# Attention over graphs: score products on 64-row tiles with dense keys, projection one slot later, slots unrolled

**Profiler page.** How to read it: one execution, slowest core, us unless ns; L and a number is a source line. 1 busy time by engine, 2 the same in 40 slices (tenths; PEclk the granted TensorE clock), 3 DMA queues, 4 the chain that set the end, 5 groups by cost and what they waited for, 6 DMA issues and landing times.

```text
span 1292.6 us, 29893 instructions
## 1 busy us (share of the span) xinstructions
PE 1254.1 (97%) x9222; PEld 1208.3 (93%) x9222; DVE 1076.8 (83%) x3539; ACT 913.9 (71%) x2885; POOL 457.0 (35%) x647
## 2 busy tenths in 40 slices
PE   4999999999999999999999999999999999999995
PEld 3999999999999999999999999999999999999994
DVE  5788888888888888888888888888888888888885
ACT  3777677677677777777767767767767777776773
POOL 1233333333333333333333333333333333333332
PEclk9999999999999999999999999999999999999998
DMA  4011111111111111111111111111111111111100
GB/s 125 21 39 46 44 38 42 47 38 38 51 38 38 51 38 38 51 38 38 50 39 38 46 43 38 44 45 38 42 47 38 38 51 38 38 47 42 39 26 25
DMA packets 58258, 55.24 MB, mean 43 GB/s; under 512 B 23808, under 2 KB 58240, under 8 KB 58240
## 3 DMA queue, kind: packets, MB, share of 16 engines
q1 hardware_dynamic: 58240, 55.01, 14.2%
HBM read 29.82 MB, written 25.17 MB: 43 GB/s over the span
## 4 chain that ended last, share of the span: by engine, by line
PE 77%; ACT 14%; DVE 7%; issue 1%; DMA 1%; SPq 0%; POOL 0%; POOLq 0%; ACTq 0%; DVEq 0%
PE o_ps L464 8%; PE pc_ps L489 6%; PE b_ps L466 6%; PE b_ps L465 6%; PE b_ps L464 6%; DVE ctx_lo L437 6%; PE o_ps L466 5%; PE o_ps L465 5%; ACT ctx_hi L324 5%; ACT k_hi L302 5%; ACT probs L286 4%; PE a_ps L464 4%; PE sc_ps L465 4%; PE a_ps L466 4%; PE sc_ps L466 4%; PE sc_ps L464 4%
## 5 line engine op out<-in xcount | busy, mean ns | idle before, releaser
L312 ACT CAST pt_hi<-pc_ps 128x512 fp32r<-128x512 f32 (+1 forms) x256 | 110.1, 483 | 308.9 <-PE pc_ps L489 308.9
L286 ACT ACTIVATE probs<-neg_scores,neg_max 128x128 f32<-128x128 f32 x768 | 302.4, 396 | 7.6 <-DVE neg_max L368 1.0
L266 POOL TENSOR_TENSOR probs<-probs,prob_inv 128x768 f32<-128x768 f32 x128 | 188.4, 1472 | 322.2 <-DVE prob_inv L442 322.2
L368 DVE CUSTOM_DVE_ANT_0 neg_scores<-sc_ps,edge_bias 128x128 f32<-128x128 f32 x768 | 172.5, 287 | 17.0 <-PE sc_ps L466 15.0
L244 POOL TENSOR_TENSOR x_bf<-x_in,out_bias 128x384 f32<-128x384 f32 x128 | 128.7, 1006 | 143.2 <-DVE resid L398 125.7
L437 DVE TENSOR_TENSOR ctx_lo<-pc_ps,ctx_hi 64x384 fp32r<-64x384 f32 x256 | 141.7, 553 | 26.6 <-ACT ctx_hi L324 24.9
L464 PE MATMUL o_ps<-wf_hi,ctx_hi 128*128 128x384 f32 x384 | 143.6, 374 | 9.1 <-DVE ctx_lo L437 5.2
L257 POOL TENSOR_SCALAR var_eps<-mean_var 128x1 f32<-128x1 f32 x128 | 28.4, 222 | 345.2 <-DVE mean_var L424 345.2
L286 ACT ACTIVATION_READ_ACCUMULATOR probs<-neg_scores,neg_max 128x1 f32 x768 | 145.2, 189 | 0.0
L464 PE MATMUL b_ps<-wv_hi,xt_hi 128*128 128x384 f32 x384 | 140.9, 367 | 0.7 <-DVE k_lo L385 0.7
L413 DVE TENSOR_TENSOR pt_lo<-pc_ps,pt_hi 128x512 fp32r<-128x512 f32 (+1 forms) x256 | 130.9, 553 | 0.5 <-ACT pt_hi L312 0.5
(11 more groups left out here) (101 smaller groups left out, 4103.9 us busy)
## 6 DMA issues: line engine op xcount, KB each, us to landing
x_in<-in_x_dram SPq DMA_DIRECT2D x128, 192.0 KB, 2.4
out_dram<-normed SPq DMA_DIRECT2D x128, 192.0 KB, 1.9
adj_in<-in_adj_dram SPq DMA_DIRECT2D x128, 16.0 KB, 2.0
stage_q<-in_L_gnn_Wq_dram SPq DMA_DIRECT2D x1, 576.0 KB, 4.0
stage_k<-in_L_gnn_Wk_dram SPq DMA_DIRECT2D x1, 576.0 KB, 5.1
stage_v<-in_L_gnn_Wv_dram SPq DMA_DIRECT2D x1, 576.0 KB, 6.3
stage_f<-in_L_gnn_Wf_dram SPq DMA_DIRECT2D x1, 576.0 KB, 7.3
bf_row<-in_L_gnn_bf_dram SPq DMA_DIRECT2D x1, 192.0 KB, 7.2
```

The costliest lines, as they stand in the source:

```text
L266: nc.gpsimd.tensor_tensor(p, p, r, ALU.mult).then_inc(probs_done, 1)
L286: last = nc.scalar.activation(probs[:, s.half(0), cols], neg_scores[:, cols], ACT.Exp, scale=-1.0, bias=neg_max[:, s.half(0), h:h + 1], ac ...
L312: nc.scalar.copy(pt_hi[:, cols], pc_ps[:, cols]).then_inc(pt_hi_done[part], 1)
L368: last = nc.vector.tensor_tensor_reduce(out=neg_scores[:, cols], in0=sc_ps[:, cols], in1=edge_bias[:, s.half(0), :], scale=-1.0, scalar=FL ...
```

**Timings so far.**

- time, median of 3 runs: 1294.64 us (1294.15 to 1295.05)
- span of the profiled execution: 1292.6 us
- PE busy: 1254.1 us, 97%
- DVE busy: 1076.8 us, 83%
- ACT busy: 913.9 us, 71%
- POOL busy: 457.0 us, 35%
- from one slot's transposes of the probabilities (start at 706.22 us) to the next slot's (715.96 us): 9.74 us
- PE waits for ctx_lo ahead of the projection, weight loads (PEld), in all: 49.6 us, 127 times
- ACT waits for the transposed probabilities, in all: 308.9 us, 128 times

**Computes.**

```python
q = heads(x @ Wq + bq); k = heads(x @ Wk + bk); v = heads(x @ Wv + bv)      # 6 heads of 64
scores = einsum("bhqd,bhkd->bhqk", q, k) / sqrt(64)
probs = softmax(scores + where(adj, 0.0, -9e15)[:, None], axis=-1)
ctx = einsum("bhqk,bhkd->bhqd", probs, v)
y = x + ctx @ Wf + bf
out = (y - mean(y)) / sqrt(var(y) + 1e-5)
```

**Change tried.** The keys are kept dense (`k_hi`, `k_lo` of the same shape as the queries), written by one instruction in place of two on ScalarE and on VectorE (`qk_lo`), and their zero fill is gone. The scores of each head are made by products over 64 rows and 128 columns; the two heads of a chunk lie on the two halves of the rows and alternate, and write to two PSUM banks. VectorE waits once for all scores. The projection of a graph moves by one slot, and stands between the transposes of the probabilities and the query/key products; the residual sum on VectorE moves behind the low parts of the transposed probabilities. The loop of four slots becomes a plain list of all slots, and the extra waits of the loop form go. Core of the diff:

```diff
-        k_hi = sb("k_hi", [128, 2, CH, GROUP, 2 * TOK], F32R)
-        k_lo = sb("k_lo", [128, 2, CH, GROUP, 2 * TOK], F32R)
+        k_hi = sb("k_hi", [128, 2, CH, GROUP * TOK], F32R)
+        k_lo = sb("k_lo", [128, 2, CH, GROUP * TOK], F32R)
...
@@ ScalarE, qk_hi @@
-                if w == "q":
-                    nc.scalar.activation(q_hi[:, par, c, :], src, ACT.Identity,
-                                         bias=b_col["q"][:, c:c + 1]).then_inc(qk_hi_done[i], 1)
-                else:
-                    for h in range(2):
-                        rows = slice(HEAD * h, HEAD * (h + 1))
-                        last = nc.scalar.activation(
-                            k_hi[rows, par, c, :, h * TOK:(h + 1) * TOK],
-                            src[rows, :].rearrange("p (g t) -> p g t", g=GROUP), ACT.Identity,
-                            bias=b_col["k"][rows, c:c + 1])
-                    last.then_inc(qk_hi_done[i], 1)
+                hi = {"q": q_hi, "k": k_hi}[w]
+                nc.scalar.activation(hi[:, par, c, :], src, ACT.Identity,
+                                     bias=b_col[w][:, c:c + 1]).then_inc(qk_hi_done[i], 1)
...
@@ VectorE, masked_max @@
+                    at = (h % 2) * 512 + p * TOK
                     last = nc.vector.tensor_tensor_reduce(
-                        out=neg_scores[:, cols], in0=sc_ps[:, cols], in1=edge_bias[:, s.half(0), :], scale=-1.0,
+                        out=neg_scores[:, cols], in0=sc_ps[:, at:at + TOK], in1=edge_bias[:, s.half(0), :], scale=-1.0,
...
@@ VectorE, slot @@
-                if s.has(-2):
-                    h = s.half(0)
-                    dve.wait_ge(proj_done, s.at(-1))
-                    dve.wait_ge(x_bf_done, s.at(-1))
-                    nc.vector.tensor_tensor(resid[:, h, :], o_ps[:, 0:HID], x_bf[:, (s.j - 2) % RING, :],
-                                            ALU.add).then_inc(resid_done, 1)
-                if s.has(0):
-                    long_met(dve, s, keys_zeroed, 1)
                     if s.after(1):
                         dve.wait_ge(exp_done, s.at(0))
-                    dve.wait_ge(scores_done[0], s.at(1))
+                    dve.wait_ge(scores_done, s.at(1))
                     masked_max(s, 0)
                     masked_max(s, 1)
-                    long_met(dve, s, keys_zeroed, 1)
-                    dve.wait_ge(scores_done[1], s.at(1))
                     masked_max(s, 2)
                 if s.has(-1):
...
                 if s.has(-2):
                     h = s.half(0)
+                    dve.wait_ge(proj_done, s.at(-1))
+                    dve.wait_ge(x_bf_done, s.at(-1))
+                    nc.vector.tensor_tensor(resid[:, h, :], o_ps[:, 0:HID], x_bf[:, (s.j - 2) % RING, :],
+                                            ALU.add).then_inc(resid_done, 1)
...
@@ TensorE, scores @@
                 for p in range(CH):
-                    last = product(sc_ps[:, p * 256:(p + 1) * 256],
-                                   [(q_hi[:, par, p, here], q_lo[:, par, p, here],
-                                     k_hi[:, par, p, s.half(0), :], k_lo[:, par, p, s.half(0), :])])
-                    if p >= 1:
-                        last.then_inc(scores_done[p - 1], 1)
+                    for i, (q, k) in enumerate(((q_hi, k_hi), (q_lo, k_hi), (q_hi, k_lo))):
+                        for h in range(2):
+                            rows = slice(HEAD * h, HEAD * (h + 1))
+                            last = nc.tensor.matmul(sc_ps[:, h * 512 + p * TOK:h * 512 + (p + 1) * TOK],
+                                                    q[rows, par, p, here], k[rows, par, p, here],
+                                                    start=(i == 0), stop=(i == 2))
+                last.then_inc(scores_done, 1)
...
@@ TensorE, projection @@
-                pe.wait_ge(ctx_lo_done, s.at(0))
-                if s.after(2):
-                    pe.wait_ge(resid_done, s.at(-1))
+                pe.wait_ge(ctx_lo_done, s.at(-1))
+                if s.after(3):
+                    pe.wait_ge(resid_done, s.at(-2))
...
@@ TensorE, slot @@
                     scores(s)
                 if s.has(-1):
                     transposed_probs(s)
+                if s.has(-2):
+                    projection(s)
                 if s.qk():
                     qk_products(s, 0)
                     qk_products(s, 1)
...
                 if s.has(1):
                     values(s)
-                if s.has(-1):
-                    projection(s)
-
-            slots(pe, slot, near=range(-1, 8), turns=((RING, 1),))
+            for s in SLOTS:
+                slot(s)
```

More of the change, by code:

```diff
@@ L31, with __init__ @@
 FIRST, LAST = -5, GRAPHS + 2
-LOOP_FROM, LOOP_TO = RING, GRAPHS - 2 * RING
 QK_CHUNKS = ((("q", 0), ("k", 0), ("q", 1)), (("k", 1), ("q", 2), ("k", 2)))
 class Slot:
-    def __init__(self, n, j, near, turns):
-        self.n, self.j, self.near, self.turns = n, j, near, turns
+    def __init__(self, n):
+        self.n, self.j = n, n % RING
     def at(self, d):
-        return self.n + d if self.near is None else self.near[self.j + d]
+        return self.n + d
     def turn(self, d, ring):
-        if self.turns is None:
-            return 16 * ((self.n + d) // ring) + 16
-        return self.turns[ring, (self.j + d) // ring]
+        return 16 * ((self.n + d) // ring) + 16
     def has(self, d):
-        return self.near is not None or 0 <= self.n + d < GRAPHS
+        return 0 <= self.n + d < GRAPHS
     def after(self, d):
-        return self.near is not None or self.n >= d
+        return self.n >= d
     def qk(self):
-        return self.near is not None or -2 <= self.n < GRAPHS - 2
+        return -2 <= self.n < GRAPHS - 2
     def half(self, d):
@@ L71, in parity @@
         return (self.j + d) % 4 // 2
[L74 to L92, removed]
+SLOTS = tuple(Slot(n) for n in range(FIRST, LAST))
 def build(nc, x, adj, Wq, bq, Wk, bk, Wv, bv, Wf, bf, out):
@@ L161, in build @@
         ident_zeroed, ident_made, consts_made = sem("ident_zeroed"), sem("ident_made"), sem("consts_made")
-        keys_zeroed = sem("keys_zeroed")
         q_scaled = sem("q_scaled")
@@ L170, in build @@
         stored = [sem(f"stored{j}") for j in range(2)]
-        scores_done = [sem(f"scores_done{i}") for i in range(2)]
+        scores_done = sem("scores_done")
         pt_done = [sem(f"pt_done{i}") for i in range(2)]
@@ L209, in slot @@
                     if s.after(-1):
-                        long_met(sp, s, x_loaded[jx], 16)
                         sp.wait_ge(xt_done, s.at(2))
@@ L215, in slot @@
                     if s.after(0):
-                        long_met(sp, s, adj_loaded[s.j], 16)
                         sp.wait_ge(edges_done, s.at(1))
@@ L219, in slot @@
                 if s.has(-2):
-                    long_met(sp, s, stored[s.half(0)], 16)
                     sp.wait_ge(normed_done, s.at(-1))
                     sp.dma_start(out[s.at(-2)], normed[:, s.half(0), :]).then_inc(stored[s.half(0)], 16)
-            slots(sp, slot, near=range(-2, 9))
+            for s in SLOTS:
+                slot(s)
             for j in range(2):
@@ L246, in slot @@
                     ja = (s.j + 1) % RING
-                    long_met(pool, s, adj_loaded[ja], 16)
                     pool.wait_ge(adj_loaded[ja], s.turn(1, RING))
@@ L254, in slot @@
                     h = s.half(0)
-                    long_met(pool, s, mean_done, 1)
                     pool.wait_ge(mean_done, s.at(-1))
@@ L266, in slot @@
                     nc.gpsimd.tensor_tensor(p, p, r, ALU.mult).then_inc(probs_done, 1)
-            slots(pool, slot, near=range(-1, 6), turns=((RING, 0), (RING, 1)))
+            for s in SLOTS:
+                slot(s)
         @block.scalar
@@ L336, in slot @@
                     nc.scalar.copy(v_hi[:, s.half(1), :], b_ps[:, 0:HID]).then_inc(v_hi_done, 1)
-            slots(act, slot, near=range(0, 9))
+            for s in SLOTS:
+                slot(s)
         @block.vector
@@ L342, in _ @@
             pc3 = pc_ps[:, 0:CH * 256].rearrange("p (c n) -> p c n", c=CH)
[L343 to L348, removed]
             dve.wait_ge(w_loaded["q"], 16)
@@ L377, in qk_lo @@
                 dve.wait_ge(qk_hi_done[i], s.at(3))
[L378 to L389, removed]
+                hi, lo = {"q": (q_hi, q_lo), "k": (k_hi, k_lo)}[w]
+                nc.vector.scalar_tensor_tensor(out=lo[:, par, c, :], in0=src, scalar=b_col[w][:, c:c + 1],
+                                               in1=hi[:, par, c, :].bitcast(F32), op0=ALU.add,
+                                               op1=ALU.subtract).then_inc(qk_lo_done[i], 1)
             def slot(s):
@@ L455, in slot @@
                                             v_hi[:, s.half(1), :].bitcast(F32), ALU.subtract).then_inc(v_lo_done, 1)
-            slots(dve, slot, near=range(-1, 9), turns=((2, -2), (2, -1)))
+            for s in SLOTS:
+                slot(s)
         @block.tensor
@@ L550, in _ @@
```

(1 more changed line is left out.)

**Effect.** About level: a run takes 0.27% more time than it did.

The changed kernel takes 1298.55 us, the kernel before 1294.68 us on the same chips: a ratio of 1.0027 with a 95% interval of 1.0016 to 1.0037. It is slower by about a quarter of a per cent; forecast were 1314 us.

The account below looks back on a forecast made before the run. TensorE bounded the kernel before; after the move a loop through the projection would: 9.76 us plus about 0.14 makes 9.90 a slot, 0.16 more, 20 us over 128 slots. Expected 1314 us, between 1282 and 1365.

Parts of the forecast that it names:

- the wait for ctx_lo would go: At the projection's weight load: its 0.38 us wait goes by using the previous slot's ctx_lo, at most 49 us over 128 slots.
- a loop sets the slot: From the transposes over projection, ScalarE, VectorE and GpSimd to the next transposes: 9.90 us, 0.16 over the old slot.
- release and restart: At the loop's close, before the next transposes may start: about 0.14 us on top of the summed 9.76.
- the first term: From transposes' start to the second query/key product's end: 2.95 us becomes 4.51 with 1.56 us of projection ahead.
- The 0.90: On ScalarE, two exponentials between the chunk's instruction and the start of ctx_hi: 0.90 us (700.42 to 701.32).
- every second slot would wait for the last key chunk: At the scores of every second slot: the later last key chunk adds a little if the scores don't shrink.
- about a microsecond: At the kernel's start and end: unrolling and the missing zero fill move them by about a microsecond.
- the score products would cost the same, half, or more: On TensorE, 1.07 us a slot: same one by one, half if heads overlap, more if short products or shape changes cost.
- The strongest way to faster: The loop closes under 9.36 us through fewer ScalarE and VectorE collisions, giving 1246 us; chance of faster overall 0.23.

**Why the prediction was wrong.**

The changed kernel is a quarter of a per cent slower because two costs together take back a little more than the removed wait gave. The wait for ctx_lo, the low part of the context, had cost TensorE an estimated 0.3 us a slot. First, the short score products bring pauses where TensorE goes from products over 128 rows to products over 64 rows and back, some 0.25 us a slot. With the projection and the residual sum put back, and everything else of the change kept, TensorE made 97% of the chain of work that ended last and still took 9.69 us a slot, against 9.74 before: 1289.75 us, half a per cent less than the kernel before (ratio 0.9951). Second, the move of the projection puts its 1.66 us between the transposes of the probabilities and the query and key products; key chunks come later, and in 63 slots the scores wait for k_lo, the low part of a key chunk, which makes those slots 9.87 us and not 9.71. That is some 10 us in all, and the changed kernel (1298.55 us, ratio 1.0027) is 9 to 10 us slower than with the projection put back.

Neither cost is the cause alone. With the move kept and nine full-row score products on the dense keys, the kernel took 1296.02 us, only 2.5 us less, since the paths through the moved projection then hold the slot at 9.65 and 9.88 us in turn. With both costs out, TensorE's stretches come to an estimated 9.45 us a slot; that kernel was not run.

Point by point:

- That the wait for ctx_lo would go: right. The weight load of the projection waited in 127 slots before and waits once now. But the forecast gave this to the move. With the projection back in its place it waits in 3 slots, and in 127 with the plain list of slots alone, so dense keys do it without the move: ctx_lo comes earlier when a key chunk is one instruction on ScalarE and VectorE. The move bought nothing that the rest of the change hadn't. The forecast's 0.38 us a slot, given as the most, is idle time of the weight load; in TensorE's stretches the wait was worth about 0.3.
- That a loop sets the slot, from the transposes over the moved projection, ScalarE's exponentials, VectorE and GpSimd to the next transposes: not shown for the changed kernel. There the probabilities are ready at 706.89 us and the transposes start at 706.94, but they start 0.21 us after the last score products, as they do where the probabilities come 1.6 us early (the projection put back). Path and TensorE end together, at 9.71 us. The loop shows where the pauses are gone (9.65 us, with a wait for the probabilities in 64 slots) and with padded keys: the move on those, with 128-row score products and the list of slots, took 1403.85 us (8.2% more than the kernel before), with slots of 10.39 and 10.83 us. Dense keys shorten these two to 9.65 and 9.88 on products of the same shape.
- The size of this loop: wrong, and this is the step that failed. The forecast summed 9.76 us and 0.14 for release and restart, 9.90, or 0.16 more than the old slot of 9.74. The same path in the changed kernel is 697.25 to 706.94, 9.69 us, no longer than the old slot. Term by term: to the end of the second query/key product 4.57 us (forecast 4.51); from the start of the chunk's instruction to the exponentials 0.38 (forecast 0.47, an instruction's full duration, where the next one starts before it ends); two exponentials to the start of ctx_hi 0.77 (forecast 0.90); ctx_hi to the end of the scaling 3.88 (forecast 3.88); releases 0.04 and 0.05 (forecast 0.14 with a restart, part of which shows in the first term). The first term is 0.06 too short, the rest 0.27 too long. The Trainium skill, page "ScalarE: Activation LUTs", section "What ACT_TABLE_LOAD costs", says that back-to-back ACTIVATEs overlap by about 93 ns; the trace agrees for the chunk and the exponential behind it (start 701.86 us and 0.47 long, the next at 702.24, 0.09 before its end). The 0.90 was read in a slot of the kernel before whose second chunk was a key in two half-height instructions; the exponential behind them did not overlap (699.93 and 0.47 long, the next at 700.42), and ctx_hi followed the second exponential by 0.50 us (700.82 to 701.32), where it takes 0.39 in the other kind of slot. Why was not tried. That other kind, in the same trace, had the shorter terms, 0.37 behind the chunk that starts at 709.35 and 0.78 to ctx_hi:

```profile
709.72 0.39 ACT L286 ACTIVATE probs<-neg_scores,neg_max 128x128 f32<-128x128 f32 x1
...
710.50 0.95 ACT L324 CAST ctx_hi<-pc_ps 64x384 fp32r<-64x384 f32 x2
```

- That every second slot would wait for the last key chunk and "add a little": right, and this is what the move costs in the end, 0.16 us in those slots, 9.87 against 9.71. So "slower" came out by luck in part: the term that the forecast rested on, at the 9.69 us that it measured, would have made the slot 0.05 us shorter than the old one. The mean slot, 9.79, is 0.11 below the forecast 9.90, which is 14 us over 128 slots. The plain list of slots brought 3 us alone (1292.17 us), more than the "about a microsecond" of the forecast. 1314 - 14 - 3 = 1297; measured were 1298.55.
- That the score products would cost the same, half, or more: left open in the forecast, which held that it would not matter. The products themselves cost the same: from the first to the last start the eighteen short ones take 0.95 us (705.79 to 706.74), the nine long ones took 0.95. To this come the pauses at the change of tile shape: 0.27 us from the last value product to the scores where 0.17 is the pace, 0.20 from the last score products to the transposes where it was 0.12, and 0.06 in the transposes. With the projection moved the loops lie close behind them, and taking them away brings only 2.5 us. With it back, they are what is left.
- The strongest way to faster, the loop closing in under 9.36 us and 1246 us in all: the loop closed in 9.69, and TensorE's own slot with the pauses would have been 9.69 too.

**What to carry to other kernels.**

A wait that one engine shows could here be taken away from the side of the engine that was late (ScalarE and VectorE, one instruction for two); moving the waiter instead put its work into other paths. Before moving a stage, follow each path from the place where it goes to the next point that the same engine waits for, and compare it with the slack there: 1.02 us of slack on the way to the probabilities stood against 1.66 us of projection, and dense keys just made up the difference. When such a path is summed from a trace, take distances between starts, not durations (0.09 us here), and read each term in every kind of slot: the slot with two-piece keys gave 0.90 us for a term that is 0.77 with whole ones, as it was in the other kind of slot. And when one cost is taken away and little comes back, a second may lie just behind it; only a run without either tells what both are worth.

**What the runs showed of the hardware.**

The two heads do run at the same time, and it brings nothing here. Groups of products by line, operation and shape (busy us, mean ns of one):

```profile
L424 PE MATMUL sc_ps<-k_lo,q_hi 64*128 64x128 f32 x768 | 105.4, 271 | 0.0
L424 PE MATMUL sc_ps<-k_hi,q_lo 64*128 64x128 f32 x768 | 105.4, 271 | 0.0
```

768 products of 271 ns would be 208 us one by one; the busy time is 105.4, so two are always under way together, as the pairs in the timeline show (0.27 or 0.28 us for two). But pairs start 0.11 us apart (705.96, 706.07), which is the pace of one 256-column full-row product before (0.12). The granted clock is 1.00 in this stretch, the level of 2.4 GHz, as it was before. Full-row products of 384 columns start 0.17 to 0.18 us apart and those of 256 columns 0.12, so that 128 columns more cost an estimated 0.06 us. Something other than the columns sets the pace of the pairs. Their weight loads start 0.11 us apart too (705.79, 705.90, 706.01), but no run tells whether it is these or the short fp32r products. The Trainium skill, page "TensorEngine Tiling (Array Packing)", section "Theoretical Speedup", gives up to 2x for a contraction of 64 rows or fewer; the trace shows the overlap but no gain, and the measurement decides for this shape.

The change of tile shape is not free: the weight load of the scores idles 0.25 us a slot without a releaser (32.4 us in 128 slots with the projection back), and with the projection moved full-row products in the same place start 0.10 us sooner. The Trainium skill, page "TensorEngine Tiling (Array Packing)", section "Key Properties", says that changing the tiling mode drains TensorE; the trace agrees in that it shows a pause at each change, of about 0.1 us (0.10 ahead of the scores, 0.08 behind them).
